# The lookups of an embedding bag are summed by accumulating gathers instead of by VectorE

### What does this kernel compute?

```python
x = dense_x
for W, b in bot:                      # 13 -> 512 -> 256 -> 64
    x = jax.nn.relu(x @ W.T + b)
E = jax.vmap(lambda tab, ix: tab[ix].sum(axis=1), in_axes=(0, 1), out_axes=1)(emb_tables, sparse_idx)
Tcat = jnp.concatenate([x[:, None, :], E], axis=1)
Z = jnp.einsum('bim,bjm->bij', Tcat, Tcat)
li, lj = np.tril_indices(T + 1, k=-1)
R = jnp.concatenate([x, Z[:, li, lj]], axis=1)
h = R
for i, (W, b) in enumerate(top):      # 415 -> 512 -> 256 -> 1
    h = h @ W.T + b
    h = jax.nn.sigmoid(h) if i == len(top) - 1 else jax.nn.relu(h)
```

### Which lines change?

A gather writes straight into `sums`: the first lookup's rows are written, those of the second to fourth are added to them by the DMA. The pairs of tables of a group are dealt into four batches. For each lookup GpSimd issues the batches in turn, and before a batch it waits until that batch's gathers of the lookup before have landed. The ring of fetched rows, the reductions on VectorE and the table of landing times go; `sums` has four places instead of three, and TensorE waits for the batches themselves. The core of the diff:

```diff
@@ -20,14 +20,13 @@
 SPANS = ((1, 6), (2, 4), (3, 4), (3, 6), (3, 4), (2, 6), (2, 6))
 MASK_RING = 8
 AHEAD = 5
-FETCH_RING = 8
-SUMS_RING = 3
+SUMS_RING = 4
+BATCHES = ((0, 3), (3, 6), (6, 8), (8, 13))
 PIECES = 3
 PART = 7
 RAW_RING = 4
 STAGES = 12
 ACT_SAMPLES, DVE_SAMPLES = (0, 1, 2), (3,)
-US_HEAD, US_PAIR, US_SPLIT, US_STEP, US_DENSE, US_MARGIN = 6.0, 10.1, 15.0, 6.6, 30.0, 14.0
 
 
 def dlrm_kernel(nc, dense, sparse_idx, kept_idx, emb, kept_rows, bw0, bb0, bw1, bb1, bw2, bb2, tw0x, tw0z, tb0, tw1, tb1,
@@ -93,8 +92,16 @@
         for j in range(blocks):
             block_at[m, h, blocks * (g - spans[uses[m][0]][0]) + j] = blocks * i + j
 
-    fetches = [(g, k) for g in range(groups) for k in range((tables - kept_of[span_of[g]]) // 2)]
-    fetch_end = [sum(1 for f in fetches if f[0] <= g) for g in range(groups)]
+    batches, landed = [], {}
+    issued = [0] * len(BATCHES)
+    for g in range(groups):
+        pairs = (tables - kept_of[span_of[g]]) // 2
+        for l in range(lookups):
+            for n, (first, end) in enumerate(BATCHES):
+                members = range(2 * first, 2 * min(end, pairs))
+                batches.append((g, l, n, members, issued[n]))
+                issued[n] += len(members)
+                landed[g, n] = issued[n]
 
     span_units = [blocks * 2 * kept * size for size, kept in SPANS] + [0]
     units_before = [span_units[0]]
@@ -111,16 +118,6 @@
     def units_after_stage(g, stage):
         return units_before[g * STAGES + stage + 1]
 
-    landed_at_stage = []
-    at = US_HEAD + 2 * US_PAIR + US_SPLIT * first_halves
-    for g in range(groups):
-        at = max(at, US_HEAD + US_PAIR * fetch_end[g])
-        for stage in range(STAGES):
-            landed = int((at - US_HEAD - US_MARGIN) / US_PAIR)
-            landed_at_stage.append(min(max(landed, fetch_end[g]), len(fetches)))
-            at += US_DENSE / STAGES
-            at += US_STEP / blocks * (units_before[g * STAGES + stage + 1] - units_before[g * STAGES + stage])
-
     emb_rows = emb.rearrange("t r d -> (t r) d")
     idx_by_lane = sparse_idx.rearrange("(g p) t l -> p g (t l)", p=P)
 
@@ -137,7 +134,6 @@
         row_ids = sb("row_ids", [P, groups, per_group], I32)
         base_int = sb("base_int", [P, most_fetched, lookups], I32)
         table_base = sb("table_base", [P, per_group])
-        fetched = sb("fetched", [P, FETCH_RING, 2, lookups, dim])
         sums = sb("sums", [P, SUMS_RING, most_fetched // 2, 2, dim])
         identity = sb("identity", [P, P])
         identity_16 = sb("identity_16", [P, P], BF16)
@@ -197,8 +193,7 @@
         identity_made = sem("identity_made")
         consts_set = sem("consts_set")
         ids_ready = sem("ids_ready")
-        gathered = [sem(f"gathered{k}") for k in range(FETCH_RING)]
-        summed = sem("summed")
+        gathered = [sem(f"gathered{n}") for n in range(len(BATCHES))]
         raw_in = [sem(f"raw_in{n}") for n in range(RAW_RING)]
         high_made = sem("high_made")
         high_placed = sem("high_placed")
@@ -319,18 +314,21 @@
                                pattern=[[-1, P]], channel_multiplier=1).then_inc(identity_made, 1)
 
             pool.wait_ge(ids_ready, 1)
-            for n, (g, k) in enumerate(fetches):
-                if n == fetch_end[0]:
-                    pool.wait_ge(ids_ready, 2)
-                if n >= FETCH_RING:
-                    pool.wait_ge(summed, n - FETCH_RING + 1)
-                for t in range(2):
-                    for l in range(lookups):
-                        column = (2 * k + t) * lookups + l
-                        pool.indirect_dma_start(
-                            out=fetched[:, n % FETCH_RING, t, l, :], out_offset=None, in_=emb_rows,
-                            in_offset=bass.IndirectOffsetOnAxis(ap=row_ids[:, g, column:column + 1], axis=0),
-                        ).then_inc(gathered[n % FETCH_RING], 16)
+            for g, l, n, members, before in batches:
+                if l == 0 and n == 0:
+                    if g == 1:
+                        pool.wait_ge(ids_ready, 2)
+                    if g >= SUMS_RING:
+                        pool.wait_ge(turned, 2 * (g - SUMS_RING) + 2)
+                if before > 0:
+                    pool.wait_ge(gathered[n], 16 * before)
+                for t in members:
+                    column = t * lookups + l
+                    pool.indirect_dma_start(
+                        out=sums[:, g % SUMS_RING, t // 2, t % 2, :], out_offset=None, in_=emb_rows,
+                        in_offset=bass.IndirectOffsetOnAxis(ap=row_ids[:, g, column:column + 1], axis=0),
+                        compute_op=ALU.bypass if l == 0 else ALU.add,
+                    ).then_inc(gathered[n], 16)
 
         @block.scalar
         def _(act):
@@ -463,16 +461,6 @@
                 if r == 0 and i >= 2:
                     dve.wait_ge(multiplied, i - 1)
                 dve.tensor_copy(counts_to(v, 1), counts_from(1)).then_inc(high_copied, 1)
-
-            def sum_lookups(begin, end):
-                for n in range(begin, end):
-                    g, k = fetches[n]
-                    if g >= SUMS_RING and k == 0:
-                        dve.wait_ge(turned, 2 * (g - SUMS_RING) + 2)
-                    dve.wait_ge(gathered[n % FETCH_RING], 16 * 2 * lookups * (n // FETCH_RING + 1))
-                    dve.tensor_reduce(sums[:, g % SUMS_RING, k, :, :],
-                                      fetched[:, n % FETCH_RING, :, :, :].rearrange("p t l d -> p t d l"),
-                                      AX.X, ALU.add).then_inc(summed, 1)
 
             def make_rest(b):
                 dve.wait_ge(high_placed, b + 1)
@@ -591,15 +579,11 @@
             for v in range(blocks):
                 copy_counts(v)
             make_masks(blocks + AHEAD - 1, blocks + AHEAD)
-            summed_to = 0
             for unit in range(units_before[0]):
                 k, r = divmod(unit, blocks)
                 kept_units(unit, unit + 1)
                 if k + 1 < first_halves:
                     split_parts(k + 1, parts * r // blocks, parts * (r + 1) // blocks)
-                due = max(summed_to, int(((unit + 1) * US_SPLIT / blocks + US_SPLIT - US_MARGIN) / US_PAIR))
-                sum_lookups(summed_to, due)
-                summed_to = due
             dve.wait_ge(bot_loaded, 16 * 7)
             relu("bot1", 0)
             relu("bot2", 0)
@@ -608,10 +592,6 @@
 
             for g in range(groups):
                 for stage in range(STAGES):
-                    due = landed_at_stage[g * STAGES + stage]
-                    if due > summed_to:
-                        sum_lookups(summed_to, due)
-                        summed_to = due
                     if stage < 2:
                         place_high(g, stage)
                     elif stage < 6:
@@ -699,7 +679,9 @@
                     pe.wait_ge(placed_low, 2 * g + 1)
                     pe.wait_ge(placed_high, 2 * g + 1)
                     pe.wait_ge(kept_added, uses_done[s])
-                pe.wait_ge(summed, fetch_end[g] - fetched_pairs + min(octets[n][-1] + 1, fetched_pairs))
+                for b, (first, _) in enumerate(BATCHES):
+                    if first in octets[n]:
+                        pe.wait_ge(gathered[b], 16 * landed[g, b])
                 for k in octets[n]:
                     if k < fetched_pairs:
                         rows = sums[:, g % SUMS_RING, k, :, :]
```

### What does the profiler show before the change?

The page is one execution under the profiler, slowest core; times in us unless marked ns, Lnnn a source line. Parts: engine busy times, 40 slices in busy tenths (PEclk is TensorE's granted clock), DMA queues, the critical chain, the costliest instruction groups (busy, mean ns, idle before and its releaser), DMA issues.

```text
span 1859.2 us, 34750 instructions
## 1 busy us (share of the span) xinstructions
PE 1437.6 (77%) x13592; PEld 1094.5 (59%) x13592; DVE 1293.8 (70%) x2451; ACT 894.9 (48%) x1708; POOL 1275.6 (69%) x1353
## 2 busy tenths in 40 slices
PE   4666677887978879788797878786968787878855
PEld 1333355765756657566575757575756565756654
DVE  6677777787785867758677676766767677675722
ACT  4455545445454453544545354546453535444423
POOL 7777666577776676767777675767676767776660
PEclk9687788998998989889899889898989898988966
DMA  5776673452333323233232322323434243353210
GB/s 175 263 244 233 208 258 127 174 186 79 129 105 103 127 79 128 90 116 131 79 130 79 129 79 74 129 75 131 145 115 175 90 173 131 132 182 128 77 22 0
DMA packets 69114, 243.17 MB, mean 131 GB/s; under 512 B 26734, under 2 KB 37758, under 8 KB 59597
## 3 DMA queue, kind: packets, MB, share of 16 engines
q1 hardware_dynamic: 25348, 196.10, 28.3%
q0 software_dynamic: 43008, 44.13, 9.8%
q10 hardware_dynamic: 598, 0.73, 0.1%
HBM read 211.95 MB, written 28.91 MB: 130 GB/s over the span
## 4 chain that ended last, share of the span: by engine, by line
PE 59%; DVE 16%; ACT 15%; issue 6%; DMA 4%; SPq 0%; ACTq 0%; DVEq 0%
PE kept_ps L657 31%; ACT z L405 10%; PE count_ps L639 9%; DVE counts L465 7%; PE work_ps L735 6%; PE work_ps L723 4%; DMA raw<-in_kept_rows 3%; ACT counts L350 3%; DVE vec L517 3%; DVE sums L473 2%; PE work_ps L765 2%; PE work_ps L743 2%; DVE raw L479 1%; PE work_ps L667 1%; PE work_ps L709 1%
## 5 line engine op out<-in xcount | busy, mean ns | idle before, releaser
L330 POOL DMA_INDIRECT fetched<-in_emb,row_ids x1344 | 1274.1, 948 | 535.4 <-issue 398.8
L657 PE MATMUL kept_ps<-table,counts 128*128 128x192 bf16 x7840 | 861.6, 267 | 5.7 <-DVE table L484 5.2
L350 ACT ACTIVATE counts<-count_ps 128x784 bf16<-128x784 f32 x640 | 527.4, 824 | 665.0 <-PE count_ps L639 653.7
L465 DVE CAST counts<-count_ps 128x784 bf16<-128x784 f32 x640 | 622.9, 973 | 260.8 <-PE count_ps L639 240.6
L657 PEld LDWEIGHTS kept_ps<-table,counts 128*128 128x128 bf16 x7840 | 692.1, 106 | 151.7 <-issue 140.0
L639 PE MATMUL count_ps<-code_mask,lo_mask 32*128 32x392 bf16 x2560 | 247.7, 366 | 278.9 <-ACT counts L350 160.1
L639 PEld LDWEIGHTS count_ps<-code_mask,lo_mask 32*128 32x128 bf16 x2560 | 77.1, 92 | 407.0 <-issue 373.9
L405 ACT ACTIVATE z<-work_ps 32x56 f32<-32x56 f32 x768 | 197.4, 257 | 114.0 <-PE work_ps L723 105.8
L457 DVE TENSOR_SCALAR code_mask<-ramp,kept_code 128x392 bf16<-128x392 f16 x640 | 217.8, 341 | 0.0
L473 DVE TENSOR_REDUCE sums<-fetched 128x128 f32<-128x512 f32 x168 | 172.3, 1032 | 0.1
L525 DVE COPY z<-work_ps 32x56 f32<-32x56 f32 x256 | 66.6, 260 | 57.1 <-PE work_ps L723 53.0
(11 more groups left out here) (55 smaller groups left out, 556.9 us busy)
## 6 DMA issues: line engine op xcount, KB each, us to landing
table<-split_rows SPq DMA_DIRECT2D x60, 2352.0 KB
split_rows<-table SPq DMA_DIRECT2D x12, 2352.0 KB
fetched<-in_emb,row_ids POOLq DMA_INDIRECT x1344
raw<-in_kept_rows SPq DMA_DIRECT2D x84, 224.0 KB, 2.8
tw0z_sb<-in_tw0z SPq DMA_DIRECT2D x1, 1792.0 KB
row_ids<-in_sparse_idx SPq DMA_DIRECT2D x1, 660.0 KB, 9.1
bw_sb<-in_bw ACTq DMA_DIRECT2D x1, 512.0 KB
tw_sb<-in_tw SPq DMA_DIRECT2D x1, 512.0 KB
```

The source lines that it names most:

```text
L330: pool.indirect_dma_start(out=fetched[:, n % FETCH_RING, t, l, :], out_offset=None, in_=emb_rows, in_offset=bass.IndirectOffsetOnAxis(ap=r ...
L350: act.activation(counts_to(v, 0), counts_from(0), ACT.Copy).then_inc(low_copied, 1)
L465: dve.tensor_copy(counts_to(v, 1), counts_from(1)).then_inc(high_copied, 1)
L657: last = pe.matmul(kept_out(at), counts[:, i % 2, c, :], table[:, k % 2, c, :], start=(at % 2 == 0 and h == 0 and c == 0), stop=(h == 1 an ...
```

### What were the times without the change?

| | |
|---|---|
| time, median of 3 runs | 1864.69 us (1860.68 to 1871.21) |
| profiled execution, its own time | 1861.01 us |
| its span | 1859.2 us |
| PE, matmul busy | 1437.6 us (77%) |
| DVE (VectorE) busy | 1293.8 us (70%) |
| POOL (GpSimd) busy | 1275.6 us (69%) |
| ACT (ScalarE) busy | 894.9 us (48%) |
| gather queue (q0), packets' time as a share of 16 DMA engines | 9.8% |
| granted TensorE clock, mean | 0.881 |

### What did the forecast say?

The prediction took TensorE with its two copying engines to set the end, GpSimd not being the limit. Taking 52 us (37 of sums, 15 of copies) from 1864.69 gave about 1812 us, range 1745 to 1885.

### Did it help?

The edit cost 25.5% of the run time.

The changed kernel takes 2340.09 us (median; 2339.4 to 2342.7) where the kernel before takes 1864.95 us: 1.2547 times as long, with a 95% interval of 1.251 to 1.2584. It is 475 us slower, far outside the forecast range.

A forecast was written before the change was run, and what follows sets the result against it.

The forecast's parts named there:

- likeliest case: On GpSimd: 1344 gathers at plain cost take 1673 us, plus 44 for the last group, some 1720 us, so not the limit.
- strongest rival: On GpSimd: adding gathers cost more; with half as much busy time again (0.47 us each), about 2200 us; slower given 0.28.
- the margin: On GpSimd: 137 us of waits for the ring over 1008 adding gathers, 0.14 us each.
- 1720: On GpSimd: its estimated end in us, with adding gathers priced as plain ones and 44 us for the last group.
- What VectorE's sums were worth: On VectorE: of 172.3 us of sums taken off, only what lies on the chain counts, 52 us.
- 37 for their 2% of the chain: On VectorE: sums standing on the chain of waits, 2% of the span, about 37 us, including the last 5.65 us stretch.
- 15 for the copies behind them: On VectorE: copies of counts behind a sum start up to 1.03 us earlier, put at 15 of 130 us.
- The waits between lookups: On GpSimd: a batch's wait for its previous lookup is hidden by 14 to 18 other gathers, 17 us or more.

### Why was the prediction wrong?

The main cause: an indirect gather that adds keeps GpSimd busy 1.55 us where a plain one keeps it 0.94, and GpSimd had room for 0.14 us of those 0.61 before the kernel would take longer than the kernel before. With plain gathers in every place of the changed kernel (nothing added) it took 1821.2 us; with the adding 2340.1 us. So the adding alone costs 519 us. GpSimd was busy 611 us longer; the other 92 us fit into time that it had to spare, for with plain gathers its last one began 135 us before the end, and the last group's own work takes about 44 of them.

- *The step that failed.* The prediction's likeliest case took an adding gather to cost GpSimd what a plain one does, 1673 us for all 1344 with their issue, and so left GpSimd out of the sum. Measured, the gathers are busy 1882.7 us, and with 409.6 us of issue that is 2292 us; the last gather begins at 2294.2 us, and the last group's own work makes it 2337.5.
- *The way to a slower kernel was named, with the right mechanism.* The prediction's strongest rival was that an adding gather costs GpSimd more. It gave the margin as 0.14 us for each adding gather, and about 2200 us if adding cost half as much busy time again. It costs 0.61 us more, 64% again: 1673 + 1008 x 0.61 + 44 = 2332 us. The error was to put 0.28 on being slower and to end the range at 1885 us, when no row of the trace before held an adding gather and a margin of 0.14 us is 15% of a plain one. That margin holds only up to the time of the kernel before; below the forecast of 1812 us there were 1812 - 1720 = 92 us, 0.09 us a gather.
- *What VectorE's sums were worth came out close.* The prediction gave 52 us to taking them off: 37 for their 2% of the chain and 15 for the copies behind them. With plain gathers the changed kernel was 48.5 us faster than the kernel before beside it (1821.2 against 1869.7 us), of 172.3 us of sums. With the sums cut to a copy in the kernel before, it was 34.5 us faster for 132 us less of VectorE. The reduction is worth a little over a quarter of its busy time here. No run tests the split into 37 and 15, and some of the 48.5 us may be the clock's and not the sums': in the profiles the same 13592 matmuls kept TensorE busy 1426.6 us where it was 1437.6, at a mean granted clock of 0.892 where it was 0.881.
- *The waits between lookups were rightly left out.* The 14 to 18 gathers of other batches do hide the landing: with plain gathers GpSimd waited 0.9 us for landed lookups in the whole run.
- *It is GpSimd's own time, not the queue's.* With only one lookup of four adding, the changed kernel took 1932.7 us, again 0.61 us for each adding gather although 60 or more plain ones lie between two runs of them. With half the width of the added rows nothing changed (2340.4 us), and with half the rows an adding gather was busy 1.42 us in place of 1.55. What GpSimd does in the extra time stays open.

At these prices the change is a bad trade. A pair of tables needs six adding gathers, 6 x 0.61 = 3.6 us of GpSimd, to spare VectorE 1.03 us of reduction, a little over a quarter of which was on the path.

The Trainium skill, in "DMA: Bandwidth & Descriptors", section "SWDGE vs HWDGE vs iDMA", says that an accumulating DMA can be issued from GpSimd alone. By that rule the extra cannot be moved off the engine that paces it. No run here tries another engine.

### What carries over to other kernels?

A gather that adds is not a gather with a free sum: price it by the engine that issues it, before counting what another engine saves, and where no trace holds the instruction, look first at how thin the margin is. The room that the kernel had on GpSimd was better spent on more plain gathers: four tables in place of six left to TensorE's counting for three groups, a ring for fetched rows of 12 places in place of 8 with a table of landing times that reckons the first group 60 us later, as measured (1793.4 us so far), and two additions in place of a strided reduction took 1767.6 us, 5.3% less than the kernel before. Fewer counted tables alone gave 1842.7 us, because GpSimd still waited 89.8 us for the ring. How much a cheaper sum is worth depends on what else paces the kernel: the two additions gave 26 us for 53 us less of VectorE, half, where a copy in place of the reduction gave a quarter in the kernel before.

### What did the runs show of the hardware that was not expected?

- An indirect gather's price on GpSimd is mostly one of the instruction. Plain ones of 128, 64 and 32 rows are busy 0.94, 0.90 and 0.87 us, adding ones 1.55, 1.42 and 1.34; in adding ones a row of 32 floats costs what one of 64 does. The Trainium skill, in "DMA: Bandwidth & Descriptors", section "Anatomy of one DMA — SWDGE (gpsimd) path", calls the time of descriptor generation "small, variable". No trace shows how much of GpSimd's busy time that generation is. The busy time itself is not small here: it sets the pace of the changed kernel, and for adding gathers of 128 rows it repeats to 0.01 us over most of the trace.
- Adding gathers go out in more packets: 43008 for 1344 plain ones is 32 each, and 155904 is 336 x 32 + 1008 x 144. With half the rows there are 91392, or 80 for each adding gather. The bytes stay (44.13 MB with all rows), while the queue's share of the 16 DMA engines rose from 11.4% of 1818.2 us with plain gathers to 18.4% of 2337.5 us. That is an estimated 207 and 430 us an engine, so the packets' time about doubled.
- TensorE's clock was not the same over the same work, and why stays open. The rows below are the stretch of groups 0 to 3, with 4140 matmuls each, of the kernel with plain gathers, the changed kernel, the kernel before with sums cut to a copy, and the kernel before (start and end, length, busy us of PE, PEld, DVE, ACT and POOL, mean granted clock with 1 for 2.4 GHz throughout, DMA share, GB/s).

```profile
267.47:744.17 476.70, 400.81 (x4140) 312.10 (x4136) 324.83 (x647) 243.98 (x437) 360.47 (x382) 0.93 0.40 128
```

```profile
265.28:751.29 486.01, 411.42 (x4140) 318.95 (x4136) 323.36 (x647) 243.91 (x437) 398.80 (x287) 0.90 0.46 120
```

```profile
266.69:752.88 486.19, 411.01 (x4140) 318.65 (x4136) 329.81 (x692) 244.15 (x437) 339.90 (x360) 0.90 0.38 125
```

```profile
267.44:755.14 487.70, 404.95 (x4140) 314.95 (x4136) 364.51 (x692) 243.89 (x438) 339.60 (x359) 0.92 0.36 123
```

The clock was 0.93, 0.90, 0.90 and 0.92 and TensorE's busy time 400.8, 411.4, 411.0 and 405.0 us. From the first row to the second the stretch is 9.3 us longer and TensorE busy 10.6 us more, while VectorE and ScalarE are busy the same within 2 us; that the clock makes the whole difference is likely but not shown. The third has plain gathers, so the adding is not what the clock follows. A lower clock may also be why the changed kernel was only 1.7 us ahead of the kernel before in these groups, though a gain was there: its TensorE was busy 6.5 us more for the same matmuls. Each row is one profile, and such a stretch is not enough to price a change of 2%.
